# Moving the normalisation and the sums of squares behind the maxima of piece 6, and the output transposes ahead of the first value matmuls, in a differential attention kernel

### What is the reference?

```python
A1 = jnp.einsum('bhqd,bhkd->bhqk', Q1, K1) * scaling
A2 = jnp.einsum('bhqd,bhkd->bhqk', Q2, K2) * scaling
A1 = jnp.where(causal, A1, neg_inf)
A2 = jnp.where(causal, A2, neg_inf)
attn = jax.nn.softmax(A1, -1) - lam * jax.nn.softmax(A2, -1)
O = jnp.einsum('bhqk,bhkd->bhqd', attn, V)
rms = jnp.sqrt(jnp.mean(O * O, -1, keepdims=True) + EPS)
O = O / rms * rms_scale * (1.0 - LAMBDA_INIT)
```

### What was edited?

In TensorE's queue the output transposes move from behind piece 1 to behind piece 3, directly ahead of the first half of the value matmuls. In VectorE's queue the normalisation of the same pair moves from behind the maxima of piece 1 to behind the maxima of piece 6, and the sum of squares from behind the maxima of piece 7 to directly behind the normalisation. No instruction is added or removed.

```diff
--- before.py
+++ after.py
@@ -846,7 +846,7 @@
                                 if ahead:
                                     max_tile(ahead, k)
                                     k += 1
-                            if j == 1 and pair_at(b, p, -2):
+                            if j == 3 and pair_at(b, p, -2):
                                 out_transpose(pair_at(b, p, -2))
                             if j in (3, 6) and prev:
                                 values(prev, j // 3 - 1)
@@ -969,10 +969,12 @@
                                     max_tile(ahead, k)
                                     k += 1
                             g = j // 2
+                            if j == 6 and pair_at(b, p, -2):
+                                normalise(pair_at(b, p, -2))
+                            if j == 6 and pair_at(b, p, -3):
+                                square_sum(pair_at(b, p, -3))
                             if j % 2 == 0:
                                 continue
-                            if g == 0 and pair_at(b, p, -2):
-                                normalise(pair_at(b, p, -2))
                             if g == 1 and is_last(b) and p == PAIRS - 3:
                                 output_weights(attention_link)
                             if g == 1 and is_last(b) and p == PAIRS - 2:
@@ -985,8 +987,6 @@
                                 dve.wait_ge(s_hn, 1)
                                 for early in NORMED_BY_DVE:
                                     normed_heads(nc.vector, early).then_inc(s_hng_dve, 1)
-                            if g == 3 and pair_at(b, p, -3):
-                                square_sum(pair_at(b, p, -3))
 
                 rows_projected_dve(dve)
                 attention_link = dve_chain(dve)
```

### What did one profiled run look like?

One profiled execution on the slowest core, in us unless ns is written; L12 is line 12 of the kernel. 1 busy time (PEld: TensorE's weight loads), 2 busy tenths in 40 slices (PEclk: granted clock), 3 DMA queues, 4 the chain that ended last, 5 costly groups with the idle time before them and its releaser, 6 DMA issues. The chain is left out here.

```text
span 815.6 us, 23439 instructions
## 1 busy us (share of the span) xinstructions
PE 691.4 (85%) x7520; PEld 413.4 (51%) x7520; DVE 666.1 (82%) x1775; ACT 523.9 (64%) x1031; POOL 364.7 (45%) x949
## 2 busy tenths in 40 slices
PE   0877689999999999999999999999998692599980
PEld 0444345555555555555555555555553291177660
DVE  5666678898888888898988898889895459888947
ACT  0545316777777777787777777777776453678642
POOL 4444414555555555565656565656564730000000
PEclk9998757999999999999999999999997996899995
DMA  4699974222222222212221212122100000000003
GB/s 135 221 376 385 336 266 128 66 60 61 59 62 57 63 62 58 64 57 63 57 69 51 69 52 71 49 62 57 52 4 2 1 2 1 0 1 1 1 1 103
DMA packets 67498, 67.03 MB, mean 82 GB/s; under 512 B 10002, under 2 KB 58068, under 8 KB 67412
## 3 DMA queue, kind: packets, MB, share of 16 engines
q1 hardware_dynamic: 67412, 65.84, 25.5%
HBM read 33.17 MB, written 31.72 MB: 80 GB/s over the span
## 5 line engine op out<-in xcount | busy, mean ns | idle before, releaser
L935 DVE TENSOR_REDUCE nmax<-psum 128x1 f32<-128x512 f32 (+3 forms) x768 | 408.2, 593 | 52.6 <-PE psum L772 52.0
L905 ACT ACTIVATE probs<-psum 128x512 f32<-128x512 f32 x640 | 346.8, 597 | 136.9 <-PE psum L800 136.7
L704 POOL TENSOR_SCALAR_AFFINE_SELECT probs<-probs 128x256 f32<-128x256 f32 (+1 forms) x448 | 191.2, 447 | 192.5 <-ACT probs L905 192.4
L768 PE MATMUL psum<-k_st,q_st 48*128 48x512 bf16 (+3 forms) x1024 | 262.9, 310 | 7.2 <-DVE res L394 2.7
L800 PE MATMUL psum<-q_st,k_st 51*128 51x512 bf16 (+3 forms) x1024 | 214.2, 306 | 5.8 <-ACT probs L905 4.8
L770 PE MATMUL psum<-diag_r,diag_l 64*128 64x128 bf16 x1024 | 206.1, 223 | 0.0
L772 PE MATMUL psum<-diag_r,diag_l 64*128 64x64 bf16 x1024 | 184.4, 192 | 0.0
L817 PE MATMUL psum<-probs,v_aug 128*17 128x512 f32 (+3 forms) x2048 | 167.9, 447 | 2.3 <-POOL probs L704 2.3
L772 PEld LDWEIGHTS psum<-diag_r,diag_l 64*128 64x128 bf16 x1024 | 100.4, 98 | 42.1 <-issue 5.5
L800 PEld LDWEIGHTS psum<-q_st,k_st 51*128 51x128 bf16 x1024 | 68.8, 95 | 70.2 <-ACT probs L905 36.3
L770 PEld LDWEIGHTS psum<-diag_r,diag_l 64*128 64x128 bf16 x1024 | 98.5, 97 | 7.3 <-issue 0.3
(11 more groups left out here) (172 smaller groups left out, 822.6 us busy)
## 6 DMA issues: line engine op xcount, KB each, us to landing
q_st<-q_scratch SPq DMA_DIRECT2D x128, 96.0 KB, 2.4
k_st<-k_scratch SPq DMA_DIRECT2D x128, 96.0 KB, 2.5
q_scratch<-probs SPq DMA_DIRECT2D x16, 384.0 KB, 3.4
k_scratch<-probs SPq DMA_DIRECT2D x16, 384.0 KB, 3.1
v_scratch<-v_out SPq DMA_DIRECT2D x8, 544.0 KB, 3.7
v_aug<-v_scratch SPq DMA_DIRECT2D x64, 68.0 KB, 1.8
q_scratch<-probs SPq DMA_DIRECT2D x16, 256.0 KB, 3.1
k_scratch<-probs SPq DMA_DIRECT2D x16, 256.0 KB, 3.0
```

What stands on the lines that cost most here:

```text
L704: ins = nc.gpsimd.affine_select(out=v, in_=v, compare_op=ALU.is_ge, fill=0.0, base=0, pattern=[[0, v.shape[1]], [1, P]], channel_multiplie ...
L768: nc.tensor.matmul(bank[:, a * w:(a + 1) * w], q_st[r0:r0 + KR, s, qb * P:w], k_st[r0:r0 + KR, s, 0:w], start=True, stop=False)
L905: nc.scalar.activation(probs[:, p % 2, g, j % 2], psum[:, exp_bank(p, j), :], ACT.Exp, scale=SCALE).then_inc(s_prob, 1)
L935: nc.vector.tensor_reduce(nmax[:, p % 2, qb, combos[0]:combos[-1] + 1:2], bank[:, 0:len(combos) * w].rearrange("p (a n) -> p a n", n=w), A ...
```

### How long did it take before?

| what | us |
|---|---|
| median of three runs (lowest to highest) | 817.17 (816.03 to 817.37) |
| profiled execution: its own time | 817.36 |
| profiled execution: span of the trace | 815.6 |
| TensorE matmul, busy | 691.4 (85%) |
| VectorE, busy | 666.1 (82%) |
| ScalarE, busy | 523.9 (64%) |
| GpSimd, busy | 364.7 (45%) |
| one attention round (piece 7 maximum at 403.34 and at 411.40) | 8.06 |

### Faster or slower?

Run time went up by 1.2%.

The changed kernel takes 826.9 us (median of four runs, 824.09 to 829.04) against 816.7 us for the kernel before on the same chip (median of four as well, with one more execution than the 817.17 us above): a ratio of 1.0123 with a 95% interval of 1.0091 to 1.0155. It is slower by some 10 us, where 824.5 us with a range of 812 to 831 had been forecast. The profiled execution took 826.85 us, its trace spans 825.1 us (815.6 before).

A forecast was written before the change was run, and what follows sets the result against it. The prediction took a loop through TensorE and ScalarE to set the 8.06 us attention rounds, with no engine full. A new wait of piece 3 adds 0.12 us in each of 62 rounds, +7.4 us, giving 824.5 us, range 812 to 831.

The forecast's parts named there:

- A loop through TensorE and ScalarE sets the round of 8.06 us: In the 64 attention rounds no single engine is full; a loop through TensorE and ScalarE sets each round's 8.06 us.
- The wait for the nrow copy goes away: On TensorE, the output transposes lose their 0.36 us wait for the nrow copy, since pieces 2 and 3 run ahead.
- Piece 3 waits for the exponential of piece 0 instead: On TensorE, piece 3 waits for piece 0's score bank; values start at 415.5 to 415.6 instead of 415.42, 0.1 to 0.15 us more.
- VectorE's path gives about the same, 8.15 to 8.2 us: On VectorE, piece 7's maximum starts about 0.1 us late and transposes follow the fifth tile: rounds of about 8.15 to 8.2 us.
- the sum for one round: Over the attention rounds, +0.12 us in each of 62 rounds, +7.4 us in all.
- The strongest way to the other side: Piece 0's exponential frees its bank earlier and VectorE's earlier start is kept: a third of 0.36 us saved in 62 rounds, about 810 us.

### Why was the prediction right in the outcome, and where its steps missed?

The change moved three things. TensorE's output transposes went from behind piece 1 to behind piece 3, directly ahead of the first value matmuls. VectorE's normalisation and sum of squares went behind the maxima of piece 6. The forecast was 824.5 us, slower by 7.4 (817.17 and 7.4 make 824.6, a rounding); measured were 826.9 us against 816.7, slower by 10.2 (ratio 1.0123, interval 1.0091 to 1.0155).

**Main cause.** The two moves close a loop that did not bind before: second maximum of a round, fifth tile (it needs the bank of that maximum), transposes, first value matmuls, the tiles of pieces 4 to 6 behind them, their maxima, normalisation and squares, maximum of piece 7 and the five behind it up to the second one of the next round. Its parts sum to 8.23 us in the trace after, and most rounds take 8.23 or 8.24, against 8.06 before. Take either the transposes or the normalisation out of this loop and the loss goes. With the transposes back behind piece 1, and VectorE's part kept, the rounds take 7.87 us and the kernel 802.2 us. With the normalisation behind the maxima of piece 3, where VectorE waits 1.01 us anyway, and the transposes kept, the rounds take 7.99 us and the kernel 817.3 us.

**A loop through TensorE and ScalarE sets the round of 8.06 us: missed.** Before the change VectorE was in the loop that bound. VectorE starts six maxima at 407.42 us; the first three take 1.75 us and end at 409.17, and the third of them, the fifth tile's, empties the bank that the tile of piece 6 needs. That tile starts at 409.23, and behind it and the second value matmuls the tile of piece 7, at 410.93. Its maximum starts at 411.40, and from there VectorE works without a gap through the squares, five maxima and the normalisation to the same place of the next round, 415.49. The parts are 1.75, 0.06, 1.70, 0.47 and 4.09, in sum 8.07 us. The rows of the kernel before (timelines of VectorE and of TensorE):

```profile
407.42 3.27 DVE L935 TENSOR_REDUCE nmax<-psum 128x1 f32<-128x512 f32 x6
```

```profile
407.36 1.27 PE L817 MATMUL psum<-probs,v_aug 128*17 128x512 f32 x16
...
409.23 0.28 PE L768 MATMUL psum<-k_st,q_st 48*128 48x256 bf16 x1
...
410.93 0.33 PE L768 MATMUL psum<-k_st,q_st 48*128 48x384 bf16 x1
```

No row names the wait of the tile of piece 6, since it hides behind matmuls in flight. With the normalisation and the squares alone moved behind the maxima of piece 6, and nothing changed on TensorE and ScalarE, the rounds fell to 7.87 us: the loop over the nrow copy had that much slack, 0.19 us a round.

**The wait for the nrow copy goes away: right.** It was 0.36 us a round ahead of the transposes. The idle time there was 22.3 us in all, most of it put down to the copy, and is 1.5 us after:

```profile
L833 PE MATMUL psum<-ident,o_t 128*128 128x128 f32 x256 | 40.3, 280 | 22.3 <-ACT nrow L888 20.4
```

The removal of TensorE's largest named wait came with a slower kernel, as this wait was not on the loop that bound. By the Trainium skill, "Perfetto Trace Analysis", section "Identifying the Most-Contended Engine", the engine with the highest occupancy is to be optimised first, and TensorE is to be judged by the share of its peak rate and by the busy time of its weight loads, not by that of its matmuls. Here VectorE was 82% busy before, TensorE's weight loads 51%, and the trace agrees in this: VectorE's part of the change alone gained 15.1 us.

**Piece 3 waits for the exponential of piece 0 instead, and that alone makes the round 0.1 to 0.15 us longer: half right.** The wait is there, 0.26 us, and from the nrow copy to the value matmuls this path takes 2.25 us with VectorE out of the way, just as the forecast summed it (413.27 to about 415.5). What was mis-sized is the rest of the round, which had been taken as unchanged. From the value matmuls to the next nrow copy it was 5.91 us before and is 5.73 after. The 5.91 us held the hidden wait of the tile of piece 6, which starts 1.87 us behind the start of the value matmuls before (409.23 against 407.36) and 1.69 after. With the normalisation moved back, VectorE starts the maxima ahead of it 0.99 us before the value matmuls, where it started them 0.06 us behind. So the path over ScalarE takes 7.99 us in all, less than the 8.06 before, and could not have made the kernel slower. The direct test: with the exponential of piece 0 moved ahead of the nrow copy, and the rest of the change kept, piece 3 waits no more, the rounds stay at 8.24 us and the kernel at 825.1 us, within the spread of the changed kernel. Only with the first loop already opened, by the normalisation behind the maxima of piece 3, was the same swap worth something: 7.99 to 7.87 us a round, 810.4 us.

**VectorE's path gives about the same, 8.15 to 8.2 us: right mechanism, size a little low.** The forecast named the fifth tile's wait for the second maximum and the transposes behind it, as a check beside the other path, and this is what binds. The mis-sized term is the start of the maximum of piece 7: about 0.1 us late was forecast, 0.20 was measured (4.24 us behind the value matmuls, 4.04 before). The rest lies in the sum for one round, 0.12 us forecast and 0.17 measured, over 62 rounds. That the number came out near is partly luck: the path that it was summed from does not bind, and the one named as a check does.

**The strongest way to the other side (810 us, if VectorE's earlier start were kept): not taken,** though the forecast had the ingredient. The earlier start is worth 0.19 us a round with the transposes left behind piece 1 (8.06 to 7.87). VectorE's part alone earned 15.1 us; the transposes ahead of the values turned that into a loss of 10.2. TensorE's part alone cost 65 us (882.3 us, rounds of 9.13), since there the normalisation waits 1.10 us for the late transposes and stands ahead of the maxima that the next tiles wait for. So of the two moves one is good, the other is bad, and the bad one is mended in part by the good one.

The Trainium skill, "Perfetto Trace Analysis", section "Optimization Strategy", says that a gap which repeats on the engine that should be full can mean that there is no buffer for the next tile. This trace agrees for the gap of 0.26 us ahead of piece 3, which starts when one of three score banks comes free. The tile of piece 6 before and the fifth tile after wait for one of three banks too, and start 0.06 us behind the maximum that empties it, but their rows show no gap.

What stays open: with the normalisation behind the maxima of piece 3 the rounds are 0.07 us shorter than in the kernel before, and its measured time is the same (817.3 us both). Eight rounds in a row take 64.4 us instead of 64.9, as the one at a change of sequence is longer (8.56 us against 8.31), which should still give 4 us. The profiled execution did gain 3.3 us (814.0 against 817.4), at a mean granted clock of 0.934. The other nine had 0.921 to 0.929, where none of the thirteen of the kernel before had less than 0.930. That the lower clock took the gain is likely and not shown. Nor was the sum of squares moved alone.

### What carries over to other kernels?

Where several engines hand a round to each other through a few banks, write the round as closed loops, one for each resource that comes free, and sum all of them anew after a change. A stretch "from here on as before" is only safe when no hidden wait in it depends on what moved. Before moving an operation ahead of a long group, ask what stands behind that group on the other engines; work placed behind maxima that wait for the group closes a loop, while the same work placed in the wait itself left the rounds no longer than before. And when a change has two halves, time each alone: here one was worth 1.7% and was buried by the other. A wait that a trace names is worth something only if it lies on the loop that binds.

### What did the runs show of the hardware that was not expected?

A wait of 0.18 us was named in no row of its round: the row of the tile in the kernel before shows no idle time, and only its start against the end of a maximum on another engine (409.23 and 409.17) gives it away. The 0.18 us are the difference between its 1.87 us behind the value matmuls and the 1.69 in the changed kernel. The handover from a VectorE maximum to a TensorE tile was 0.06 us in three kernels, that from a ScalarE copy to TensorE 0.15 us (413.83 to 413.98 before).

In the kernel with TensorE's part alone one group of value matmuls took 2.34 us where 1.27 is usual; the row of that stretch shows the granted clock at 0.50, that is 1.2 instead of 2.4 GHz. It followed stretches in which TensorE had paused for ScalarE (columns: stretch, length, busy us and instructions of PE, PEld, DVE, ACT, POOL, then the granted clock, DMA share and GB/s):

```profile
410.00:414.00 4.00, 3.42 (x54) 2.17 (x47) 3.02 (x7) 3.36 (x7) 2.31 (x6) 1.00 0.09 27
415.70:418.00 2.30, 2.30 (x19) 0.52 (x19) 2.02 (x6) 0.00 (x0) 0.47 (x2) 0.50 0.20 42
```

That round took 9.94 us from one normalisation to the next, where the other rounds at a change of sequence took 9.50. No run shows whether the pauses brought the lower clock. The changed kernel's trace has one such round (10.01 us where 8.43 is usual, clock 0.51 over 3.2 us).

In nearly all comparisons the longer executions of a kernel are those with the lower mean granted clock. The changed kernel took 824.1 us at 0.937 and 829.0 at 0.925, the one with TensorE's part alone 879.2 and 879.5 us at 0.937 and 885.1 and 885.4 at 0.931 and 0.932, the one with VectorE's part alone 798.3 us at 0.932 and 802.2 to 802.9 at 0.926. With the normalisation behind the maxima of piece 3 it is looser: 813.7 us at 0.929 and 818.9 at 0.928. So a few microseconds between two kernels say little until their clocks are put beside them. The loss of 10.2 us is larger than this spread, and the round times show it without it.
